# A macaron block with linear attention on eight cores: chunks of 128 tokens, shared PSUM banks, and Newton steps for the layer norms' reciprocal square roots

**Trace summary.** One profiled execution on the slowest core, in us unless ns is written; L12 is line 12 of the kernel. 1 busy time (PEld: TensorE's weight loads), 2 busy tenths in 40 slices (PEclk: granted clock), 3 DMA queues, 4 the chain that ended last, 5 costly groups with the idle time before them and its releaser, 6 DMA issues.

```text
span 191.6 us, 4388 instructions; the slowest of 8 cores (179.0 to 191.6 us)
## 1 busy us (share of the span) xinstructions
PE 157.5 (82%) x1897; PEld 90.2 (47%) x1897; DVE 118.8 (62%) x242; ACT 67.1 (35%) x113; POOL 58.1 (30%) x64
## 2 busy tenths in 40 slices
PE   7300699699789999899799997999999999999800
PEld 2100434446243655577474653655567556355500
DVE  2303748985872496569974799944572588783230
ACT  3030234364347695500024952312123233444200
POOL 2007105335444229411312267003033060244000
PEclk9955579889999999999999888655788888888855
DMA  5998100000000000000000000000000000300003
GB/s 133 269 286 242 56 0 2 3 0 0 0 0 3 2 0 3 0 3 7 5 0 3 0 2 3 3 0 3 3 3 3 0 0 0 109 0 3 0 28 94
DMA packets 4504, 6.11 MB, mean 32 GB/s; under 512 B 384, under 2 KB 3712, under 8 KB 4480
## 3 DMA queue, kind: packets, MB, share of 16 engines
q1 hardware_dynamic: 4480, 5.77, 10.3%
HBM read 4.72 MB, written 1.05 MB: 30 GB/s over the span
## 4 chain that ended last, share of the span: by engine, by line
PE 45%; DVE 25%; issue 15%; ACT 8%; POOL 4%; POOLq 0%; DVEq 0%; ACTq 0%
PE ps L915 22%; PE ps L982 6%; DVE xn L582 6%; PE ps L1095 4%; PE ps L1047 3%; PE ps L929 3%; DVE stats L558 3%; PE ps L1069 2%; DVE scores L664 2%; DVE h L604 2%; DVE xr L623 2%; DVE kcum L657 2%; ACT elu_e L461 2%; DVE rden L683 2%; PE ps L1077 2%
## 5 line engine op out<-in xcount | busy, mean ns | idle before, releaser
L351 POOL TENSOR_TENSOR hT<-h,hT 128x512 f16<-128x512 f32 x22 | 26.2, 1194 | 54.8 <-ACT hT L440 54.8
L915 PE MATMUL ps<-xT,wg 128*128 128x512 f16 x96 | 30.1, 444 | 0.6 <-ACT silu L435 0.3
L915 PE MATMUL ps<-xT,wu 128*128 128x512 f16 x96 | 28.1, 420 | 1.3 <-DVE h L604 1.3
L440 ACT ACTIVATE hT<-h 128x512 f16<-128x512 f32 x24 | 15.1, 630 | 38.6 <-DVE h L604 38.6
L982 PE MATMUL ps<-wd,hT 128*128 128x256 f16 x192 | 27.7, 295 | 0.3 <-DVE hT L616 0.2
L604 DVE SCALAR_TENSOR_TENSOR h<-ps,silu 128x512 f32<-128x512 f32 x24 | 16.5, 689 | 16.6 <-ACT silu L435 8.6
L982 PEld LDWEIGHTS ps<-wd,hT 128*128 128x128 f16 x192 | 19.6, 105 | 8.0 <-issue 2.7
L929 PE MATMUL ps<-ident,xn 128*128 128x128 f32 x48 | 8.5, 318 | 17.4 <-DVE xn L582 17.2
L435 ACT ACTIVATE silu<-ps 128x512 f32<-128x512 f32 x24 | 14.2, 590 | 15.7 <-PE ps L915 15.6
L915 PEld LDWEIGHTS ps<-xT,wu 128*128 128x128 f16 x96 | 9.3, 106 | 16.3 <-issue 7.6
L915 PEld LDWEIGHTS ps<-xT,wg 128*128 128x128 f16 x96 | 9.6, 107 | 13.4 <-issue 6.3
(11 more groups left out here) (96 smaller groups left out, 220.8 us busy)
## 6 DMA issues: line engine op xcount, KB each, us to landing
xin<-x SPq DMA_DIRECT2D x4, 256.0 KB, 8.3
out<-xr SPq DMA_DIRECT2D x4, 256.0 KB, 2.5
wg<-w_gate SPq DMA_DIRECT2D x1, 768.0 KB, 8.1
wu<-w_up SPq DMA_DIRECT2D x1, 768.0 KB, 10.5
wd<-w_down SPq DMA_DIRECT2D x1, 768.0 KB, 13.0
wqkv<-w_qkv SPq DMA_DIRECT2D x1, 768.0 KB, 11.5
wo<-w_out SPq DMA_DIRECT2D x1, 256.0 KB, 11.4
bv<-b_v SPq DMA_DIRECT2D x1, 128.0 KB, 7.0
```

Source lines behind the costliest of these rows:

```text
L351: nc.gpsimd.tensor_tensor(hT16[:, s // KF, s % KF, 1, :], h32[:, n % 2, :], hT16[:, s // KF, s % KF, 0, :], ALU.subtract).then_inc(h_lo_do ...
L440: nc.scalar.activation(hT16[:, s // KF, s % KF, 0, :], h32[:, n % 2, :], ACT.Copy).then_inc(h_hi_done, 1)
L915: last = nc.tensor.matmul(dst, stationary, moving, start=(i == 0), stop=(i == len(terms) - 1))
```

**Timings so far.**

- time, median of 3 runs: 190.04 us (188.24 to 190.13)
- span of the profiled execution, slowest core: 191.6 us
- spans of the eight cores in it: 179.0 to 191.6 us
- mean granted TensorE clock of the cores: 0.825 (191.6 us) to 0.937 (179.0 us)
- TensorE matmul busy: 157.5 us, 82%, 1897 instructions
- VectorE busy: 118.8 us, 62%, 242 instructions
- ScalarE busy: 67.1 us, 35%, 113 instructions
- GpSimd busy: 58.1 us, 30%, 64 instructions
- chain that ended last: TensorE 45%, VectorE 25%, issue 15%, ScalarE 8%, GpSimd 4%

**Reference program.**

```python
def _layernorm(x, axis=-1, eps=1e-05):
    m = jnp.mean(x, axis=axis, keepdims=True)
    v = jnp.var(x, axis=axis, keepdims=True)
    return (x - m) / jnp.sqrt(v + eps)

# _L0_attn_ref: 16 heads of 16 features, causal linear attention
    qkv = x @ qkv_w + qkv_b
    ...
    q_prime = jax.nn.elu(q) + 1.0
    k_prime = jax.nn.elu(k) + 1.0
    kv_prod = jnp.einsum('bhld,bhle->bhlde', k_prime, v)
    kv_cumsum = jnp.cumsum(kv_prod, axis=2)
    context = jnp.einsum('bhld,bhlde->bhle', q_prime, kv_cumsum)
    k_cumsum = jnp.cumsum(k_prime, axis=2)
    norm = jnp.einsum('bhld,bhld->bhl', q_prime, k_cumsum)
    output = context / (norm[..., None] + EPS)
    return output @ out_w + out_b

# _L0_ffn_ref: 256 -> 768 -> 256, int32 weights times 1/127
    gate = jnp.einsum('bsd,hd->bsh', x, wg)
    up = jnp.einsum('bsd,hd->bsh', x, wu)
    h = jax.nn.silu(gate) * up
    return jnp.einsum('bsh,dh->bsd', h, wd)

# the block
    x = x + 0.5 * _L0_ffn_ref(_layernorm(x, axis=-1), ...)
    x = x + _L0_attn_ref(_layernorm(x, axis=-1), ...)
    x = x + 0.5 * _L0_ffn_ref(_layernorm(x, axis=-1), ...)
```

**Change tried.** Attention's chunks stay whole: one score product has 128 keys and 256 columns, the past is one product of 128 columns for each group of heads, and the values another, in 16 matmuls a chunk. All states of a half are made by one batch of products, masked once by VectorE, and summed by GpSimd. The mask of the scores is split: VectorE masks two of the four banks out of PSUM, ScalarE copies the other two and GpSimd masks them in place. The PSUM banks are given to products by tables, step by step, so that successive gate and up products go to different banks. The reciprocal square root is a first guess from the bits and three Newton steps, ten dependent small VectorE instructions. Identity and masks are made on VectorE from a scan and a transpose instead of GpSimd's affine_select; gate and up weights are loaded in thirds; the elu is max(min-exp, x+1) from one PSUM read; the comparison of the weights with the limits runs early and sums its flags on TensorE instead of a GpSimd reduction at the end. The order of work on every engine is new (not shown), as are the warming matmuls: 40, all ahead of the first layer's products, instead of 33 in six places.

```diff
+RSQRT_MAGIC = float(0x5F3759DF)
+XT_BANK = ((0, 1), (6, 0), (6, 7), (2, 4), (2, 7), (6, 3))
+GATE_BANK = (2, 4, 6, 0, 3, 7, 1, 5, 3, 6, 7, 1, 4, 2, 4, 2, 4, 1, 4, 1, 6, 0, 1, 6)
+UP_BANK = (3, 5, 7, 1, 5, 3, 6, 7, 1, 5, 3, 5, 6, 7, 1, 6, 7, 2, 7, 2, 3, 5, 2, 3)
+DOWN_BANK = ((2, 4), (2, 4), (0, 5), (4, 7))
+QK_BANK = ((0, 6, 5, 7), (0, 6, 4, 7))
+SC_BANK = ((4, 5, 6, 7), (1, 2, 4, 5), (0, 1, 2, 3), (0, 1, 2, 3), (1, 2, 3, 4), (0, 1, 2, 3), (4, 5, 6, 7), (3,
+    4, 5, 6))
+NUM_BANK = (7, 5, 4, 0, 0, 1, 3, 5)
...
-            load_ffn(0, wg, w_gate)
-            load_ffn(1, wu, w_up)
-            load_ffn(2, wd, w_down)
+            for i in range(3):
+                sp.dma_start(wg[:, i].bitcast(I32), w_gate[i]).then_inc(w_gate_loaded[i], 16)
+                sp.dma_start(wu[:, i].bitcast(I32), w_up[i]).then_inc(w_up_loaded[i], 16)
+            sp.dma_start(wd[:, :, :].bitcast(I32), w_down.rearrange("(k p) n -> p k n", p=P)).then_inc(w_down_loaded, 16)
             load_x(1)
-            for i, (dst, src) in enumerate(((wqkv, w_qkv), (wo, w_out))):
-                sp.dma_start(dst[:, :, :], src.rearrange("(k p) n -> p k n", p=P)).then_inc(att_w_loaded[i], 16)
...
-            pool.wait_ge(consts_ready, 1)
-            nc.gpsimd.affine_select(out=ident[:, :], in_=ident[:, :], compare_op=ALU.not_equal, fill=1.0,
-                                    base=0, pattern=[[-1, P]], channel_multiplier=1)
-            nc.gpsimd.affine_select(out=causal[:, :], in_=causal[:, :], compare_op=ALU.is_ge, fill=0.0,
-                                    base=0, pattern=[[1, P]], channel_multiplier=-1)
-            heads = same_head[:, :].rearrange("p (h d) -> p h d", d=D)
-            nc.gpsimd.affine_select(out=heads, in_=heads, compare_op=ALU.is_ge, fill=0.0,
-                                    base=0, pattern=[[-D, P // D], [0, D]], channel_multiplier=1).then_inc(consts_ready, 1)
-            pool.wait_ge(consts_ready, 2)
-            nc.gpsimd.affine_select(out=heads, in_=heads, compare_op=ALU.is_ge, fill=0.0,
-                                    base=D - 1, pattern=[[D, P // D], [0, D]], channel_multiplier=-1).then_inc(consts_ready, 1)
...
+            def mask_high(b, n):
+                pool.wait_ge(high_copied, b * N_CH + (n + 1))
+                own = half_scores(n, 2)
+                nc.gpsimd.tensor_tensor(own, own, causal[:, :].unsqueeze(1).unsqueeze(1).broadcast_to([P, 2, 4, P]),
+                                        ALU.mult).then_inc(high_masked, 1)
+            def add_states(b, h):
+                pool.wait_ge(ku_masked, b * 2 + (h + 1))
+                for m in range(1 + 3 * h, 4 + 3 * h):
+                    if m > 1:
+                        pool.wait_ge(state_done, b * N_ADD + m - 1)
+                    nc.gpsimd.tensor_tensor(state[:, m], state[:, m], state[:, m - 1], ALU.add).then_inc(state_done, 1)
...
+            def copy_high(b, n):
+                act.wait_ge(s_done, b * N_CH + (n + 1))
+                if n > 1:
+                    act.wait_ge(pv_done, b * N_CH + (n - 1))
+                nc.scalar.activation(half_scores(n, 2), pair_of_banks(SC_BANK[n], 2), ACT.Copy).then_inc(high_copied, 1)
...
+            def newton_rstd(b, at):
+                step = 9 * (b * N_NEWTON + at - 1)
+                def done(instruction):
+                    nonlocal step
+                    instruction.then_inc(newton_steps, 1)
+                    step += 1
+                    dve.wait_ge(newton_steps, step)
+                own(var_ready, b * N_LN + at)
+                done(nc.vector.tensor_scalar(guess[:, 0].bitcast(I32), var_eps[:, :].bitcast(I32), -0.5, RSQRT_MAGIC,
+                                             ALU.mult, ALU.add))
+                for i in range(3):
+                    now = guess[:, i % 2]
+                    done(nc.vector.scalar_tensor_tensor(out=square[:, :], in0=now, scalar=-0.5, in1=now,
+                                                        op0=ALU.mult, op1=ALU.mult))
+                    done(nc.vector.tensor_tensor(product_v[:, :], square[:, :], var_eps[:, :], ALU.mult))
+                    last = nc.vector.scalar_tensor_tensor(out=rstd[:, :] if i == 2 else guess[:, (i + 1) % 2],
+                                                          in0=product_v[:, :], scalar=1.5, in1=now,
+                                                          op0=ALU.add, op1=ALU.mult)
+                    if i < 2:
+                        done(last)
+                last.then_inc(rstd_ready, 1)
+                if at == 1:
+                    own(rstd_ready, b * N_LN + 1)
...
-            def mask(b, n):
-                dve.wait_ge(s_done, b * 2 * N_CH + (2 * n + 2))
+            def scan(b, h, f):
+                dve.wait_ge(kq_done, b * N_PROJ + (4 * h + 2 + f + 1 + 2))
+                if h:
+                    dve.wait_ge(kcum_done, b * 4 + (f + 1))
+                nc.vector.tensor_tensor_scan(kcum[:, h, f, :], ones[:, :], kT[:, h, f, :],
+                                             kcum[:, 0, f, HALF - 1:HALF] if h else 0.0,
+                                             ALU.mult, ALU.add).then_inc(kcum_done, 1)
+            def mask_low(b, n):
+                dve.wait_ge(s_done, b * N_CH + (n + 1))
+                if n > 1:
+                    dve.wait_ge(pv_done, b * N_CH + (n - 1))
+                nc.vector.tensor_tensor(half_scores(n, 0), pair_of_banks(SC_BANK[n], 0),
+                                        causal[:, :].unsqueeze(1).unsqueeze(1).broadcast_to([P, 2, 4, P]),
+                                        ALU.mult).then_inc(low_masked, 1)
+            def mask_states(b, h):
+                own_n = T - h
+                dve.wait_ge(ku_done, b * 2 + (h + 1))
                 nc.vector.tensor_tensor(
-                    scores[:, n % 2].rearrange("p w g f v q -> p (w g f v) q"),
-                    ps[:, SC:SC + 2, :].rearrange("p w (x q) -> p (w x) q", q=SUB),
...
             def constants():
+                for hd in range(H // 2):
+                    nc.vector.memset(head_base[:, hd, :], float(D * hd))
+                done(nc.vector.memset(ones[:, :], 1.0))
+                done(nc.vector.tensor_tensor_scan(count_up, ones[:, 0:P], ones[:, 0:P], 0.0, ALU.mult, ALU.add))
+                done(nc.vector.transpose(row_no, count_up[:, 0:QUAD]))
+                for q in range(1, 4):
+                    rows = slice(QUAD * q, QUAD * q + QUAD)
+                    last = nc.vector.tensor_scalar(row_no[rows, :], row_no[rows, :], float(QUAD * q), None, ALU.add)
+                done(last)
+                nc.vector.tensor_scalar(ident[:, :], count_up, row_no[:, 0:1], None, ALU.is_equal)
+                nc.vector.tensor_scalar(causal[:, :], count_up, row_no[:, 0:1], None, ALU.is_ge)
+                done(nc.vector.tensor_scalar(head_end, head_base, float(D), row_no[:, 0:1],
+                                             ALU.add, ALU.is_ge))
+                done(nc.vector.scalar_tensor_tensor(out=same_head[:, :].rearrange("p (h d) -> p h d", d=D),
+                                                    in0=head_base, scalar=row_no[:, 0:1],
+                                                    in1=head_end, op0=ALU.is_lt, op1=ALU.mult))
                 for v in range(2):
-                    nc.vector.tensor_reduce(parity[:, v:v + 1], same_head[:, v * D:P:2 * D], AX.X, ALU.add)
-            def biases(split, b):
+                    last = nc.vector.tensor_reduce(parity[:, v:v + 1], same_head[:, v * D:P:2 * D], AX.X, ALU.add)
+                done(last)
+                return steps
...
             def compare_with_limits():
-                dve.wait_ge(absmax_ready, 1)
-                nc.vector.tensor_tensor(below[:, :], absmax_all[0:1, :], upper[:, :], ALU.is_le)
-                nc.vector.tensor_tensor(above[:, :], absmax_all[0:1, :], lower[:, :], ALU.is_ge).then_inc(check_steps, 1)
-                dve.wait_ge(check_steps, 1)
-                nc.vector.tensor_tensor(within[:, :], below[:, :], above[:, :], ALU.mult).then_inc(check_steps, 1)
-                dve.wait_ge(check_steps, 2)
+                dve.wait_ge(pool_consts_ready, NL)
+                own(check_steps, 1)
+                nc.vector.tensor_tensor(flags[:, 0:NL], absmax[:, :], upper[:, :], ALU.is_le)
+                nc.vector.tensor_tensor(flags[:, NL:2 * NL], absmax[:, :], lower[:, :], ALU.is_ge).then_inc(flags_ready, 1)
+            def decide():
+                dve.wait_ge(flags_counted, 1)
+                nc.vector.tensor_tensor(within[:, :], ps[0:1, CHECK_BANK, 0:2 * NL], needed[:, :],
+                                        ALU.is_ge).then_inc(counts_taken, 1)
+                own(counts_taken, 1)
                 nc.vector.tensor_reduce(all_within[:, :], within[:, :], AX.X, ALU.min).then_inc(check_steps, 1)
-                dve.wait_ge(check_steps, 3)
+                own(check_steps, 2)
                 nc.vector.tensor_copy(use_split[:, :], all_within[:, :]).then_inc(branch_ready, 1)
...
```

(156 more changed lines are left out.)

1467 lines of the change are left out of this document (835 added, 632 removed).

**Forecast.** It took TensorE's work, its waits with VectorE and the slowest core's low clock to bound the kernel. Start, end, attention and Newton steps summed as 190 - 7.5 - 3.5 - 18 + 4, about 165 us, range 155 to 179 us.

**Effect.** Faster: a run takes 9.2% less time than it did.

The new kernel takes 171.99 us (median of 4 runs; the kernel before 189.14 us in the same comparison). The ratio is 0.908, with a 95% interval of 0.899 to 0.918. One of the four runs, at 179.37 us, had a die whose cores were granted less clock than the others (0.814 to 0.891) and is not in the ratio; the other three lie between 171.20 and 172.13 us.

The account below looks back on a forecast made before the run.

Parts of the forecast that it names:

- largest term: In attention: 18 us gained, about 10 us of TensorE work and about 8 us of waits.
- Start: Before the first gate product: without GpSimd's late constant and with weights in thirds, gate at about 16 us, 7 to 8 us gained.
- End: At the last residual: with the check of the weights early it no longer stands ahead, about 3.5 us gained.
- Attention: Fewer, wider products save about 10 us of TensorE work; shared banks and batched states take away about 8 us of waits.
- Newton steps: In six layer norms: ten dependent VectorE instructions, about 2.5 us against the power's 1 us, partly on the path, some 4 us lost.
- a window at clock 0.56: In the old kernel from 120 us: TensorE has no idle time, so less work there counts fully.
- VectorE keep nearly all of its 118.8 us: VectorE's busy time hardly falls with the change; no gain was set for it.
- VectorE as the likely limit: In attention: VectorE, with nearly all its busy time kept, becomes the likely limit; no size of its own.
- GpSimd's masks as able to hold the values back: In attention: GpSimd's new masks can delay the value products; no size given.

**Why the prediction came out right on the time and wrong on its largest term.**

The time fell from 189.1 to 172.0 us, within the range of 155 to 179 us that was forecast around 165 us. The mechanism was only in part the forecast one, and that the total came out in the range is partly luck: the largest term, attention, did not come, and a gain in granted clock that no term held stood in its place.

**The main cause is one GpSimd instruction that nothing waits for any longer.** With nothing but the old kernel's partition_all_reduce replaced by a plain product, the old kernel itself fell from 193.54 to 183.42 us (quickest runs 189.28 and 176.13 us), by 10 to 13 us where the redesign gained 17. Among cores with the same mean clock (0.935 to 0.945) the old kernel needs 179.1 us, the old kernel without that instruction 169.7 us and the new kernel 167.9 us (medians of sixteen, three and fourteen cores): the rest of the redesign added about 2 us to the 9 us of this one change. The instruction cost twice. It needs about 6 us of issue before it runs (6.00 us in the old kernel, 5.84 us in the new one with it added), and its result held up the last residual. It also held GpSimd at the start: the first affine_select began at 15.39 us with the instruction in the program, and at 2.11 us without it. The first gate product then started at 14.07 us, earlier than the new kernel's 15.82 us, with the constants still made by GpSimd and the weights still loaded whole. Adding the same instruction to the new kernel, where GpSimd's early work is only memsets and nobody reads the result, cost nothing (170.18 us). So it is not its presence that costs, but the early and the late work that stood behind it. The instruction seen held is an affine_select; why it was, and whether another would be, stays open. The Trainium skill ("GPSIMD Engine Reference", section "Instruction dispatch") says that the first call of a freshly loaded GpSimd routine pays an instruction-memory load of about 6 us that no profile row shows. The 6.00 and 5.84 us agree with that; the 13.3 us at the start are this case's own rows.

**Start, forecast 7 to 8 us: right in size.** The first gate product moved from 23.91 to 15.82 us on the slowest cores, 8.1 us, and by 7.1 us between cores of equal mean clock. The forecast saw that GpSimd's first constant was late but not what made it late. Most of the gain at the start was then lost at once: ScalarE's fixed order put the conversion of the qkv weights, which land at 24.6 us, ahead of the first high half of h, and TensorE stood idle for 5.2 us. The first down product started at 28.09 us, only 0.7 us ahead of the 28.77 us of the old kernel's core at clock 0.937. With that conversion moved behind three high halves the first down product came 5.0 us earlier and the kernel took 168.9 us, 3.1 us less than the new kernel in another comparison. No term of the sum had this wait.

**End, forecast 3.5 us: right.** From the last down product's start to the last residual's start it was 5.0 us and is 0.6 us.

**Attention, forecast 18 us (10 of TensorE's work, 8 of waits): this step failed.** At equal mean clock the stretch from the first gate product to the last down product went from 144.3 to 146.7 us. The Newton steps explain only part of that: with the square roots back on GpSimd the stretch was 140.1 us, 4.2 us less than in the old kernel, where attention alone was to give 18 us. TensorE's matmul busy time did fall, from 141.2 us (over the first 173 us of the old kernel's core at 0.937) to 137.5 us, with seven more warming matmuls. But the work that left it went to VectorE and GpSimd, and these two slow each other. VectorE's busy time rose from 118.8 to 138.5 us, and between 90 and 130 us it is 9.55 to 9.88 us of every 10. Two experiments price this. Without GpSimd's masks of the upper scores the kernel took 164.6 us, 5.6 us less than the new kernel with the reduction added on the same chip and 7.4 us less than the new kernel itself in another comparison, and VectorE's busy time fell by 6.7 us with none of its own instructions changed; a scan went from 3.39 to 1.28 us. With the square roots back on GpSimd it took 165.6 us, 6.4 us less. Each was taken alone, so the two are not to be added. Part of the shortfall is clock: the middle had a mean of 1.00 in the old core and 0.94 in the new one, which is worth at most 8.8 us, an estimate. The forecast took TensorE to be without idle time from a window at clock 0.56; in the window before it VectorE was busy 9.90 us of 10, and the old core at 0.937 had TensorE idle for 2.6 us there. The forecast had VectorE keep nearly all of its 118.8 us. It named VectorE as the likely limit and GpSimd's masks as able to hold the values back, but priced neither in the sum. That a GpSimd instruction makes a VectorE instruction wait was not in it at all. The Trainium skill ("SBUF — State Buffer", section "Who interferes with whom") says that a VectorE instruction with two SBUF inputs contends with a GpSimd instruction that reads SBUF for a shared port pair, and that the lock on it is exclusive. The trace agrees: the mask's 2.35 us and a scan's 1.28 us, less the 0.04 us between their starts, are 3.59 us, and the scan beside the mask took 3.39 us.

**Newton steps, forecast as a loss of some 4 us: right in direction, undersized.** The measured price is 6.4 us between two comparisons, and 6.9 us between the medians of cores with the same mean clock (167.9 and 161.0 us at 0.935 to 0.945). Ten dependent instructions of 0.16 to 0.17 us, 0.20 us apart, would take 2.0 us, but one can stand behind GpSimd: at 113.20 us a step took 1.18 us, and that chain 2.95 us.

**What filled the hole in the sum is the clock of the slowest core.** In the old kernel's profiled execution the cores ended between 179.0 us (clock 0.937) and 191.6 us (0.825), so the low clock was worth 12.6 us on the core that sets the time. In the timed runs it was worth less: in fourteen executions of the old kernel with all cores on record the time stood 1.7 to 1.8 us above the slowest core's span, so its timed runs of 187.6 to 190.1 us had slowest cores of about 186 to 188 us, an estimate, 7 to 9 us above 179. The new kernel's times stand 2.7 to 3.4 us above its spans, which takes about 1 us off the gain. In the profiled execution of the new kernel the cores end between 164.9 and 169.4 us with clocks of 0.929 to 0.954. The old kernel's slowest core fell from 1.00 (2.4 GHz) at about 105 us to 0.81, to 0.50 (1.2 GHz) between 122 and 134 us behind a stretch with 0.63 of 2 us busy, and then stayed at 0.81. The new kernel's slowest core had 0.50 from 110 to 114 us, behind 0.66 of 2 us busy, and went back to 1.00 at 116 us. Why the new kernel is not held at 0.81 stays open. Taking out the old kernel's seventeen warming matmuls in attention did not settle it: 195.9 us beside 193.5 us, ranges over each other, and two of eight cores were still at 0.81 late. The old kernel without its reduction had a clock of 0.74 to 0.81 on every core from 120 to 160 us in its profiled execution. More work for TensorE did not bring the 0.81 back in the new kernel either: without GpSimd's masks, with zeros in half of the scores, TensorE was busy 9.9, 7.1 to 8.1, 9.1 to 10.0 and 10.0 us in the four windows of 10 us from 90 to 130 us, and all eight cores had 1.00 there. The Trainium skill ("TensorE: Matmul & The Clock Gate", section "Seeing it yourself") describes a peak-current limit that takes a whole die to 13/16 of the clock. The value 0.81 agrees; that it takes a whole die does not, since in the old kernel cores 0 and 1 kept 1.00 from 100 to 140 us while cores 2 and 3 beside them did not.

So of the profiled 22.2 us, against a forecast of 7.5 for the start, 3.5 for the end and 14 for attention less its Newton steps, 7.1 are the start, 4.3 the end, 12.6 the slow core's clock, and the redesigned middle with its Newton steps is 2.4 us on the wrong side; the rest, 0.6 us, stands after the last residual starts.

**What to carry to other kernels.**

Ask of every custom GpSimd operation what stands behind it: here one small reduction of six columns held the first constants for 13 us and the last residual for 4 us, and taking it out was worth about 9 us at equal mean clock where the rest of the redesign was worth about 2. Before VectorE gives work to GpSimd, look at which VectorE instructions with two SBUF inputs will run beside it, and price them with the GpSimd instruction's length added; here a chain of ten tiny dependent VectorE instructions in each of six layer norms cost 6.4 us, with VectorE busy 9.55 to 9.88 us of every 10 in attention. In an eight-core program compare cores of equal clock before crediting a change, and look at where in the program the clock was low: here 12.6 of the profiled 22.2 us, and by the estimate above 7 to 9 of the timed 17, were clock.

**What the runs showed of the hardware that was not expected.**

- A GpSimd program that ends in partition_all_reduce starts its first affine_select at 15.39 us; with that instruction replaced it starts at 2.11 us. Memsets were not held: the old kernel's ran from 0.8 to 1.9 us, and those of the new kernel with the instruction added until 5.3 us.
- Cores of one die, with the same program, were granted different clocks: 0.937 on core 1 and 0.825 on core 3, and they ended 12.6 us apart.
- A VectorE instruction of four elements a partition takes 1.18 us instead of 0.16 us beside a GpSimd product.
